# Loading adj, the first two xT chunks and the first x chunk through ScalarE's queue

## The chip, the cores and the metric

One Trainium2 chip, all 8 NeuronCores. The batch of 128 is dealt over the cores, 16 graphs each, with no communication between them. The metric is the device time in microseconds of the slowest core. A core has five engines with instruction streams of their own: TensorE (PE), VectorE (DVE), ScalarE (ACT), GpSimd (POOL) and SyncE (SP, which here only starts DMAs). DMAs that SP or ScalarE starts run on the core's 16 DMA engines.

## The reference, cut to what matters

```python
def gat_heads(x, adj, W, a):                       # x [B,N,F], W [H,F,O], a [H,2O]
    Wh = einsum('bnf,hfo->bhno', x, W)
    f1 = einsum('bhno,ho->bhn', Wh, a[:, :O])
    f2 = einsum('bhno,ho->bhn', Wh, a[:, O:])
    e = leaky_relu(f1[:, :, :, None] + f2[:, :, None, :], 0.01)
    attn = softmax(where(adj > 0, e, -1e9), axis=-1)
    return einsum('bhnm,bhmo->bhno', attn, Wh)

h = elu(gat_heads(x, adj, W_heads, a_heads))       # 4 heads of 256
h = transpose(h, (0, 2, 1, 3)).reshape(B, N, -1)
out = elu(gat_heads(h, adj, W_out, a_out))         # 1 head of 256
y = relu(out @ w1 + b1) @ w2 + b2 + out
x = layernorm(x + layernorm(y) * gamma + beta)
```

x is (128, 64, 256) float32, adj (64, 64), W_heads (4, 256, 256), W_out (1024, 256). All is float32. The large products are made of high and low float32r parts, three matmuls each.

## The kernel before

Each core works on 16 graphs of 64 nodes: 8 tiles of 128 rows, two to a chunk, 4 chunks. The program is written out by hand, one instruction stream for each engine, with semaphores between them, and every stream runs strictly in its written order.

The input x comes three times, laid out differently by the host: `x_nodes` (node by node, into `x_sb`, which is called place_x in the profile; each chunk is loaded twice, into partitions 0 to 63 and 64 to 127), `x_cols` (columns on partitions, into `xT`, place_xT in the profile) and `x_rows` (into `xr`, for the residual).

The first stage, which the change touches:

- TensorE and VectorE fold the attention vectors into the weights. For heads 0 and 1 VectorE does it from `W_raw` (place_W; `score_weights_v`, line 616), for heads 2 and 3 TensorE does it from `Wt_sb` (place_Wt; `score_weights`, line 946). `score_w_copy` (line 624) brings the latter to `score_w`. These need W0, W1 and Wt, which SP loads first.
- `score_terms(c)` (line 958) multiplies `score_w` with chunk c of `xT`. It waits for `s_xt[0]`, `s_xt[1]`, or `s_xt[2]` for both later chunks. `f_copy` (line 634) copies the terms, `spread_f2` (line 642 on VectorE, 253 on GpSimd) spreads them, `score_spread(u)` (lines 991 and 992) makes the scores with the mask of adj, which VectorE's `mask` (lines 602 and 604) builds.
- `scores_1` and `shift_1` (lines 649 to 667) on VectorE, `exp_1` (line 380) on ScalarE, `softmax_1` (lines 673 to 679) on VectorE, `att_transpose` (line 1000) on TensorE make the attention weights, unit by unit (units 0 and 1 are one tile each, 2 to 4 two tiles each).
- `x_high(c)` on ScalarE (a copy, recorded on line 350 as all copies are) and `x_low(c)` on GpSimd (line 247) split chunk c of `x_sb`; `w_high(h)` and `w_low(h)` (line 235) split head h of W. `pt_high(u)` copies transposed weights from PSUM to `att1T`, `attend` (line 1018) multiplies them with x, `worow_copy` and `wo_columns` (line 978) prepare two more columns of W_out from `wo_rows` (line 968, which reads `Wot_sb`, place_Wot).

ScalarE's order at the start is w_high(0), w_high(1), x_high(0), w_high(2), w_high(3), exp_1(0), worow_copy(0), exp_1(1), x_high(1), pt_high(0), pt_high(1), worow_copy(1), the first y_high. x_high(1) waits for both halves of x chunk 1. GpSimd's order is w_low(0), w_low(1), x_low(0), spread_late_f2(2), w_low(2), w_low(3), x_low(1).

All loads are issued by SP, in the order of the listing (lines 198 to 218). It waits on nothing for them.

## Time and profile before

| | us |
|---|---|
| median of 3 runs | 137.02 |
| lowest and highest run | 134.68 and 137.69 |
| span of the profiled execution, slowest core | 133.5 |
| span of the profiled execution, fastest core | 130.0 |

| engine | busy us (share of the span) |
|---|---|
| TensorE | 108.8 (82%) |
| VectorE | 95.4 (71%) |
| ScalarE | 73.9 (55%) |
| GpSimd | 64.5 (48%) |

The profiled execution has a span of 133.5 us from the first to the last instruction on its slowest core, core 1; what lies around it isn't in the span. Over the whole span TensorE is busiest, but the shares differ by stage: in the third to the sixth of 40 slices (7 to 20 us) it is busy for 3 to 6 tenths of the time, in the ninth (27 to 30 us) for less than one tenth, and from the fourteenth on nearly always. The DMA engines are busy from the second to the thirteenth slice.

### The profile page before, as it was taken

Reading aid. Unit: us, or ns where it says so; the run is one execution under the profiler, and the core shown is the slowest. Engines: PE = TensorE matmul, PEld = TensorE weight load, DVE = VectorE, ACT = ScalarE, POOL = GpSimd, SP = SyncE. Lnnn points to the kernel's source line nnn. Section 1 sums busy time; section 2 is a strip of 40 time slices with the busy share of each in tenths; the row PEclk is TensorE's granted clock in tenths of the full one; section 3 lists DMA queues with packets and bytes.
Section 4 is the critical chain, followed back from the end, with each engine's and each line's share of the span. In section 5 each row is a group of like instructions: output and inputs, shape, how many; then the busy total and the mean of one; then the engine's idle time right before and its main releaser. Section 6 shows DMA issues by size and latency. Waiting matters only on the chain.

```text
span 133.5 us, 1984 instructions; the slowest of 8 cores (130.0 to 133.5 us)
## 1 busy us (share of the span) xinstructions
PE 108.8 (82%) x684; PEld 91.7 (69%) x684; DVE 95.4 (71%) x236; ACT 73.9 (55%) x140; POOL 64.5 (48%) x55
## 2 busy tenths in 40 slices
PE   3836559909697999998999999999997999999400
PEld 1146554402394999986999999999996899687300
DVE  5055206996678975999899943599983488989990
ACT  3021003150839899987988697876669924734000
POOL 2033003780796967999954211690252772224540
PEclk9999999995959999999999999999999999999985
DMA  0899999988997000000000000000020000020004
GB/s 8 168 266 285 123 237 312 221 172 206 218 214 192 32 0 0 5 2 0 0 0 5 0 0 0 0 5 0 0 81 0 0 5 2 0 79 0 0 0 157
DMA packets 5083, 10.00 MB, mean 75 GB/s; under 512 B 721, under 2 KB 3025, under 8 KB 4818
## 3 DMA queue, kind: packets, MB, share of 16 engines
q1 hardware_dynamic: 5074, 9.88, 30.7%
q8 instruction: 5, 0.08, 0.3%
q14 instruction: 4, 0.03, 0.1%
HBM read 8.83 MB, written 1.05 MB: 74 GB/s over the span
## 4 chain that ended last, share of the span: by engine, by line
PE 24%; DVE 19%; issue 16%; SPq 13%; DMA 10%; ACT 8%; POOL 6%; DVEq 0%; POOLq 0%; ACTq 0%
DMA place_x<-in_x_nodes 10%; SPq L193 6%; PE ps L927 5%; PE ps L928 4%; PE ps L929 4%; PE ps L1018 4%; POOL h_lo L267 3%; SPq L196 3%; DVE xr L809 2%; ACT x_hi L350 2%; DVE st L751 2%; DVE xr L796 2%; DVE diag L706 2%; DVE place_Wot L786 2%; POOL place_x L276 1%
## 5 line engine op out<-in xcount | busy, mean ns | idle before, releaser
L267 POOL TENSOR_TENSOR h_lo<-h_full,h_hi 128x512 fp32r<-128x512 f32 x16 | 20.4, 1289 | 16.5 <-ACT h_hi L350 16.5
L927 PE MATMUL ps<-Y_hi,W_hi 128*128 128x256 f32 x64 | 19.0, 297 | 1.0 <-DVE Y_lo L695 0.8
L927 PE MATMUL ps<-Wo_hi,h_hi 128*128 128x258 f32 x64 | 19.6, 306 | 0.0
L928 PE MATMUL ps<-Wo_lo,h_hi 128*128 128x258 f32 x64 | 18.1, 283 | 0.0
L929 PE MATMUL ps<-Wo_hi,h_lo 128*128 128x258 f32 x64 | 18.1, 282 | 0.0
L929 PE MATMUL ps<-Y_hi,W_lo 128*128 128x256 f32 x64 | 18.0, 282 | 0.0
L928 PE MATMUL ps<-Y_lo,W_hi 128*128 128x256 f32 x64 | 18.0, 281 | 0.0
L700 DVE SCALAR_TENSOR_TENSOR h_full<-h_full,ps 128x512 f32<-128x512 f32 x16 | 10.8, 685 | 9.4 <-ACT h_full L413 9.4
L247 POOL TENSOR_TENSOR x_lo<-place_x,x_hi 128x1024 fp32r<-128x1024 f32 x4 | 9.5, 2394 | 15.2 <-PE ps L992 10.6
L927 PEld LDWEIGHTS ps<-Y_hi,W_hi 128*128 128x128 f32 x64 | 12.1, 188 | 2.3 <-issue 1.9
L350 ACT ACTIVATE x_hi<-place_x 128x1024 fp32r<-128x1024 f32 x4 | 4.1, 1056 | 15.0 <-DMA place_x<-in_x_nodes 15.0
L927 PEld LDWEIGHTS ps<-Wo_hi,h_hi 128*128 128x128 f32 x64 | 12.1, 189 | 0.3
L928 PEld LDWEIGHTS ps<-Y_lo,W_hi 128*128 128x128 f32 x64 | 12.1, 188 | 0.3 <-issue 0.2
L928 PEld LDWEIGHTS ps<-Wo_lo,h_hi 128*128 128x128 f32 x64 | 12.2, 190 | 0.1
L929 PEld LDWEIGHTS ps<-Wo_hi,h_lo 128*128 128x128 f32 x64 | 12.1, 189 | 0.0
L929 PEld LDWEIGHTS ps<-Y_hi,W_lo 128*128 128x128 f32 x64 | 12.1, 188 | 0.0
L413 ACT ACTIVATE h_full<-h_full,ones 128x512 f32<-128x512 f32 x16 | 11.4, 722 | 0.4
L408 ACT ACTIVATE h_full<-ps 128x512 f32<-128x512 f32 x16 | 9.4, 596 | 3.8 <-PE ps L929 3.4
L350 ACT ACTIVATE Y_hi<-ps 128x1024 fp32r<-128x1024 f32 (+1 forms) x10 | 8.4, 854 | 3.8 <-PE ps L1018 2.5
L350 ACT ACTIVATE h_hi<-h_full 128x512 fp32r<-128x512 f32 x16 | 9.8, 624 | 0.8 <-DVE h_full L700 0.7
L292 POOL TENSOR_TENSOR rs<-ve,half 128x2 f32<-128x2 f32 (+1 forms) x5 | 3.6, 719 | 13.1 <-DVE ve L761 13.1
L958 PEld LDWEIGHTS ps<-score_w,place_xT 128*128 128x128 f32 x32 | 5.5, 259 | 6.2 <-DMA place_xT<-in_x_cols 3.1
(110 smaller groups left out, 282.1 us busy)
## 6 DMA issues: line engine op xcount, KB each, us to landing
place_x<-in_x_nodes SPq DMA_DIRECT2D x8, 256.0 KB, 13.5
place_W<-in_W SPq DMA_DIRECT2D x4, 256.0 KB, 12.5
place_Wot<-in_W_out_t SPq DMA_DIRECT2D x1, 1024.0 KB, 10.6
place_Wo<-in_W_out SPq DMA_DIRECT2D x1, 1024.0 KB, 20.4
xr<-in_x_rows SPq DMA_DIRECT2D x1, 1024.0 KB, 13.5
out<-xr SPq DMA_DIRECT2D x3, 256.0 KB, 2.5
place_Wt<-in_W_t SPq DMA_DIRECT2D x1, 512.0 KB, 6.3
place_xT<-in_x_cols SPq DMA_DIRECT2D x2, 256.0 KB, 10.9
```

The costliest lines, as they stand in the source:

```text
L193: sp.dma_start(x_sb[d * N:(d + 1) * N, c * G:(c + 1) * G], x_nodes[:, c * G:(c + 1) * G]).then_inc(s_x[c], 16)
L247: g_.tensor_sub(x_lo[:, c % 2], x_sb[:, c * G:(c + 1) * G], x_hi[:, c % 2].bitcast(F32)).then_inc(xsplit_lo, 1)
L267: g_.tensor_sub(h_lo[:, h], h_full[:, h], h_hi[:, h].bitcast(F32)).then_inc(h_lo_s, 1)
L350: return s_.activation(dst, src, ACT.Copy)
L408: s_.activation(h_full[:, h], ps[:, h], ACT.Exp).then_inc(h_exp, 1)
L413: s_.activation(h_full[:, h], h_full[:, h], ACT.Relu, bias=ones[:, 0:1], scale=-1.0).then_inc(h_min, 1)
L700: v_.scalar_tensor_tensor(h_full[:, h], h_full[:, h], -1.0, ps[:, h], ALU.mult, ALU.max).then_inc(h_elu, 1)
L927: mm(place, a_hi, b_hi, start=first and i == 0, stop=False)
L928: mm(place, a_hi, b_lo, start=False, stop=False)
L929: ins = mm(place, a_lo, b_hi, start=False, stop=last and i == n - 1)
L958: ins = mm(ps[:, TERM_BANKS[c], k:k + HD * 2], xT[:, c, ft, t * P:(t + 1) * P], score_w[:, ft], start=ft == 0, stop=ft == FT - 1)
L1018: ins = mm(place, xs[:, c % 2, 2 * t + b, ft * P:(ft + 1) * P], att1T[:, (c * T + t) % (2 * T), :, n], start=i == 0, stop=i == 1)
```

## The change

Five DMA starts leave SP's stream and stand at the head of ScalarE's, ahead of `w_high(0)`, in another order: adj, xT chunk 0, the two halves of x chunk 0, xT chunk 1. All the other loads stay on SP in the order that they had. Semaphores, buffers, and the instructions of the other engines are the same.

```diff
             load_w(0)
             sp.dma_start(Wt_sb, W_t).then_inc(s_wt, 16)
             load_w(1)
-            sp.dma_start(xT[:, 0], x_cols[:, 0]).then_inc(s_xt[0], 16)
-            sp.dma_start(adj_sb, adj2).then_inc(s_adj, 16)
             sp.dma_start(Wot_sb, W_out_t).then_inc(s_wot, 16)
-            sp.dma_start(xT[:, 1], x_cols[:, 1]).then_inc(s_xt[1], 16)
-            load_x(0)
             sp.dma_start(xT[:, 2:], x_cols[:, 2:]).then_inc(s_xt[2], 16)
             load_w(2)
             load_w(3)
...
+            act.dma_start(adj_sb, adj2).then_inc(s_adj, 16)
+            act.dma_start(xT[:, 0], x_cols[:, 0]).then_inc(s_xt[0], 16)
+            for d in range(2):
+                act.dma_start(x_sb[d * N:(d + 1) * N, 0:G], x_nodes[:, 0:G]).then_inc(s_x[0], 16)
+            act.dma_start(xT[:, 1], x_cols[:, 1]).then_inc(s_xt[1], 16)
             w_high(0)
             w_high(1)
             x_high(0)
```

SP's stream from its first load to W3, before (place_W is W, place_Wt and place_Wot the transposed weights, place_Wo W_out):

```order
L198 DMA a_row_sb<-in_a_row 1x1024
L199 DMA small_sb<-in_small 128x22
L196 DMA place_W<-in_W 128x2x256
L201 DMA place_Wt<-in_W_t 128x1024
L196 DMA place_W<-in_W 128x2x256
L203 DMA place_xT<-in_x_cols 128x512
L204 DMA adj_sb<-in_adj 128x64
L205 DMA place_Wot<-in_W_out_t 128x2048
L206 DMA place_xT<-in_x_cols 128x512
L193 DMA place_x<-in_x_nodes 64x1024 x2
L208 DMA place_xT<-in_x_cols 128x1024
L196 DMA place_W<-in_W 128x2x256 x2
```

After W1, SP's stream goes on like this in the changed kernel, down to x chunk 1:

```order
L203 DMA place_Wot<-in_W_out_t 128x2048
L204 DMA place_xT<-in_x_cols 128x1024
L196 DMA place_W<-in_W 128x2x256 x2
L207 DMA place_Wo<-in_W_out 128x8x256
L193 DMA place_x<-in_x_nodes 64x1024 x2
```

W_out_t now follows W1 at once, and x chunk 1 has ten DMAs ahead of it on SP instead of fifteen.

ScalarE's stream from its start, before:

```order
L350 ACT_TABLE_LOAD
L350 ACTIVATE W_hi<-place_W 128x2x256 x2
L350 ACTIVATE x_hi<-place_x 128x1024
L350 ACTIVATE W_hi<-place_W 128x2x256 x2
L380 ACTIVATE place_Wt<-place_Wt 128x256
```

and in the changed kernel:

```order
L462 DMA adj_sb<-in_adj 128x64
L463 DMA place_xT<-in_x_cols 128x512
L465 DMA place_x<-in_x_nodes 64x1024 x2
L466 DMA place_xT<-in_x_cols 128x512
L346 ACT_TABLE_LOAD
L346 ACTIVATE W_hi<-place_W 128x2x256 x2
L346 ACTIVATE x_hi<-place_x 128x1024
```

The five DMA starts stand ahead of the table load, and the rest of the stream has its order of before.

## Rows read from the trace of the kernel before

**Rows 1.** Spans and mean granted TensorE clock of three cores.

```profile
core 1: 133.5 us, clock 0.957
...
core 3: 130.7 us, clock 0.949
...
core 7: 130.0 us, clock 0.969
```

**Rows 2.** Chain that ended last, core 1, up to 41 us: start us, us, what.

```profile
12.10 7.28 SPq L193
...
19.42 13.77 DMA place_x<-in_x_nodes
```

**Rows 3.** Timeline, ScalarE, core 1: start, us, engine, line, operation [idle before <-releaser].

```profile
0.74 1.28 ACT L350 ACT_TABLE_LOAD   x1 [0.74 <-PEq L1289]
...
7.30 0.63 ACT L350 ACTIVATE W_hi<-place_W 128x512 fp32r<-128x512 f32 x1 [5.28 <-DMA place_W<-in_W]
...
21.21 1.06 ACT L350 ACTIVATE x_hi<-place_x 128x1024 fp32r<-128x1024 f32 x1 [10.84 <-DMA place_x<-in_x_nodes]
...
27.30 0.63 ACT L350 ACTIVATE W_hi<-place_W 128x512 fp32r<-128x512 f32 x1 [0.36 <-DMA place_W<-in_W]
...
33.21 1.06 ACT L350 ACTIVATE x_hi<-place_x 128x1024 fp32r<-128x1024 f32 x1 [4.16 <-DMA place_x<-in_x_nodes]
...
34.17 1.57 ACT L350 ACTIVATE att1T<-ps 64x256 fp32r<-64x256 f32 x4
```

**Rows 4.** Timeline, ScalarE, core 3: its second x_hi.

```profile
28.90 1.06 ACT L350 ACTIVATE x_hi<-place_x 128x1024 fp32r<-128x1024 f32 x1 [2.41 <-DMA place_x<-in_x_nodes]
```

**Rows 5.** Timeline, TensorE, VectorE and GpSimd, core 1.

```profile
8.71 3.54 PE L946 MATMUL ps<-small_sb,place_Wt 128*128 128x2 f32 x16 [2.67 <-DMA place_Wt<-in_W_t]
...
13.40 1.87 PE L958 MATMUL ps<-score_w,place_xT 128*128 128x8 f32 x8 [1.16 <-DVE score_w L624]
...
18.30 1.87 PE L958 MATMUL ps<-score_w,place_xT 128*128 128x8 f32 x8 [3.02 <-DMA place_xT<-in_x_cols]
...
22.34 2.36 POOL L247 TENSOR_TENSOR x_lo<-place_x,x_hi 128x1024 fp32r<-128x1024 f32 x1 [10.63 <-PE ps L992]
22.42 2.30 DVE L663 SCALAR_TENSOR_TENSOR ml<-mx 128x4 f32<-128x4 f32 x1
...
27.03 0.15 DVE L663 SCALAR_TENSOR_TENSOR ml<-mx 128x4 f32<-128x4 f32 x1
...
32.47 0.69 PE L1000 MATMUL ps<-ident,place_Wt 128*128 128x128 f32 x2
```

**Rows 6.** Windows, core 1, the last row core 3: engines, clock, DMA share, GB/s.

```profile
2.00:3.00 1.00, 0.71 (x1) 0.50 (x2) 0.91 (x1) 0.02 (x1) 0.00 (x0) 1.00 0.09 11
3.00:4.00 1.00, 1.00 (x2) 0.33 (x1) 0.00 (x0) 0.00 (x0) 0.00 (x0) 1.00 0.46 125
...
4.00:33.20 29.20, 19.07 (x63) 10.94 (x62) 15.50 (x44) 4.69 (x8) 8.61 (x6) 0.94 0.95 222
...
38.00:40.00 2.00, 2.00 (x11) 2.00 (x11) 1.09 (x4) 1.20 (x2) 2.00 (x3) 0.50 1.03 212
...
4.00:28.90 24.90, 18.25 (x62) 10.70 (x60) 14.80 (x43) 4.87 (x8) 8.77 (x6) 0.99 0.97 240
```

**Rows 7.** Timeline, SP's queue, core 1: the DMA issues that the change moves.

```profile
3.47 0.58 SPq L203 DMA_DIRECT2D place_xT<-in_x_cols  x1
4.10 0.43 SPq L204 DMA_DIRECT2D adj_sb<-in_adj  x1
...
5.14 0.54 SPq L206 DMA_DIRECT2D place_xT<-in_x_cols  x1
5.72 1.43 SPq L193 DMA_DIRECT2D place_x<-in_x_nodes  x2
```

**Rows 8.** DMA issues of the page: KB each, us to landing.

```profile
place_x<-in_x_nodes SPq DMA_DIRECT2D x8, 256.0 KB, 13.5
...
place_xT<-in_x_cols SPq DMA_DIRECT2D x2, 256.0 KB, 10.9
```

## The prediction

> **What bounds the kernel now.** I read the spans of the cores first: core 1 is the slowest with 133.5 us, core 7 the fastest with 130.0 [rows 1]. Then the chain that ended last, cut at the first matmuls of the attention: from 12.10 us on it holds a single transfer, the second half of x chunk 1. Its issue takes 7.28 us, which I read as a queue without room, and it lands 13.77 us later [rows 2]. The timeline of ScalarE shows who waits: x_high(1) starts at 33.21 after 4.16 us of idleness that this transfer ends, and `pt_high(0)`, which stands behind it in ScalarE's order, starts at 34.17 [rows 3]. Behind it come the low parts on VectorE, the second `worow_copy`, the columns of W_out and the first attend. Before that the same engine waited 10.84 us for x chunk 0, until 21.21, and got the last weight head (W3) at 27.30 [rows 3].
>
> All eight cores show an idle ScalarE ended by the same transfer in front of the second x_hi; the earliest is core 3 at 28.90, the latest core 1 at 33.21 [rows 3, 4]. The spans follow: core 3 has 130.7 us, core 1 133.5 [rows 1]. So the kernel's start is bound by the landing of x chunk 1, and 100 us of other work follow it.
>
> What bounds that landing is not the issue but the data ahead of it. Between 4.00 and 33.20 us the sixteen DMA engines are busy 0.95 of the time, at 222 GB/s [rows 6]. Everything that the program loads ahead of x chunk 1 is ahead of it in the one queue, in order. Where there is room is at the very start: the DMA share is 0.09 from 2.00 to 3.00 us and 0.46 from 3.00 to 4.00 [rows 6].
>
> **What the change does, part by part.**
>
> *SP's queue loses five DMAs.* They take SP 0.58 us (xT chunk 0), 0.43 (adj), 0.54 (xT chunk 1) and 1.43 (two of x) [rows 7], together 2.98 us of issuing. Every later load is issued some 3 us earlier, and x chunk 1's halves stand for a shorter time in front of a full queue. This is worth nothing: the second half lay 13.77 us between issue and landing [rows 2], so 3 us of earlier issue only make it lie longer. The cover is gone only if x chunk 1 would land within 3 us of its issue.
>
> *ScalarE gets five DMAs at the head of its stream,* ahead of its table load and of w_high(0). I take SP's durations for them, as no row shows ScalarE issuing: 2.98 us. The table load now runs from 0.74 for 1.28 us and w_high(0) starts at 7.30 when W0 lands [rows 3]. With the issuing in front the load would end at 0.74 + 2.98 + 1.28 = 5.0 us, 2.3 us before 7.30. Cost 0. At twice the price an issue (6.0 us) the load would end at 8.0 and w_high(0) would be 0.7 us late; behind that stand only W_lo(0) on GpSimd and x_high(0), whose reader is at 37 us. Still 0.
>
> *The data of the two queues now mix.* The moved ones are x chunk 0 (two of 256 KB), two xT chunks (256 KB each) [rows 8] and adj (32 KB by its shape), 1,056 KB. They no longer stand behind W0, Wt, W1 (and for xT chunk 1 and x chunk 0 behind W_out_t, 1 MB) but beside them. Both can't be early. At about the mean rate, 222 GB/s [rows 6], 1,056 KB are 4.8 us. If the two queues share evenly, the moved loads are all there at about 12 us, and Wt and W1 are late by up to 4.8 us:
> - Wt lands at 8.71 and `score_weights` runs 3.54 us on it, to 12.25 [rows 5]. At worst it lands at 13.5 and this ends at 17.1.
> - `score_terms(0)` starts at 13.40 now, and `score_terms(1)` waits 3.02 us for xT chunk 1 and starts at 18.30 [rows 5]. In the changed kernel xT chunk 1 is long there, and the second follows the first at once: 17.1 + 0.3 for the copy + 1.87 = 19.2 at worst; with Wt late by half of it (2.4 us) 16.8. Against 18.30 that is +0.9 to -1.5 us; I take -0.3.
> - x_low(0) on GpSimd moves from 22.34 to about 15. There it stands over VectorE's small `ml` operation, which takes 2.30 us instead of 0.15 while the two run together [rows 5] (the same operation of the next unit has the 0.15). That stall leaves the score chain, up to 2.1 us, or comes to lie on the spreads ahead of it, 0. I take 1.
>
> So the score chain is about 1.3 us earlier, between 3.6 earlier and 0.9 later. What is it worth? exp_1(0) stands behind w_high(3), at 27.30, in ScalarE's order [rows 3]; and everything stands behind x chunk 1. The second transpose of the score chain is finished at 32.47 + 0.69 = 33.16 [rows 5], and its copy by ScalarE comes at 34.17 + 0.79 = 34.96 [rows 3]: 1.8 us of slack. A chain 1.3 us earlier waits longer, one 0.9 us later is still in time. Worth 0.
>
> *x chunk 1, W2 and W3.* The bytes ahead of each are the same in both kernels, only dealt over two queues. What can change is how early the engines are full. Unused from 2 to 4 us are 0.91 + 0.54 = 1.45 us of all sixteen engines [rows 6]. The second queue's first large load is issued at about 0.74 + 0.43, the first of SP's at 1.56 behind two small ones, so part of this room is filled. Bounds: 0, if the first bytes come no earlier, and 1.45. I take the middle, 0.7 us. The landing of x chunk 1 goes from 33.2 to 32.5 and everything behind it moves along.
>
> On the landing a row and a rule can be weighed. The row: 0.95 of the DMA time is used already, so a second queue has little to win [rows 6]. The Trainium skill (DMA: Bandwidth & Descriptors, section "Issuing engines are not separate DMA queues") says that transfers started from different engines run on the same 16 DMA engines, and that starting them on several saves only the time to start them. By it the sum would be 0 where mine is -0.7; this is rival D below.
>
> **Sum.** 0 (issue) + 0 (ScalarE) + 0 (score chain) - 0.7 (landing) = -0.7 us against the profiled execution, 133.5 to 132.8 us of span. The median of the runs is 137.02, 3.5 us more than this span; what lies around the span doesn't change, so I set the same step against it: 136.3.
>
> **Rivals.**
>
> *B, faster: two queues lift the landing, not only its start.* For it: core 3 moves the same bytes at 240 GB/s and has x chunk 1 at 28.90, where core 1 has 222 and 33.21 [rows 3, 4, 6]; the rate isn't at a ceiling on core 1, and a share of 0.95 counts time in packets, not bytes. If the mixed queues bring core 1 to core 3's rate, its span goes to core 3's 130.7, 2.8 us less, and with the filled start 3.5: 133.5 us. The score chain wouldn't hold it back, as W3 is earlier too and the 2.30 us stall is gone. Against it: after some 12 us ScalarE's queue is empty, and two thirds of the way to the landing run as before.
>
> *C, slower: the first weights starve.* The moved loads all go ahead of Wt, at the rate of the start, 125 GB/s [rows 6]: 1,056 KB take 8.4 us, Wt lands at 17.1, `score_weights` ends at 20.7, the second score terms start at 22.8, 4.5 us late, and after the 1.8 us of slack 2.7 us remain: 139.7. That is the point from which it is slower by 2%: Wt at 17.1 or later. Against it: SP's W0 is issued at about the time of ScalarE's second DMA, and the rate doesn't stay at 125 GB/s for 8 us. In a sentence of its own: the Trainium skill (the same page, section "Queues, rings and completion order") has each DMA engine go round between its queues packet by packet, by which neither starves.
>
> *D, nothing moves.* The bytes ahead of x chunk 1 are the same and the start isn't filled earlier: 137.0. It is the lower end of my step.
>
> *The clock beside all of them.* TensorE is granted half its clock (1.2 of 2.4 GHz) in 38.00:40.00 [rows 6], where the first attends run, because it had waited for x chunk 1 before. With earlier scores it idles longer in front of that landing. One more such stretch costs up to 1.7 us, on one core or another; that is part of my range, not a case.
>
> **How the numbers follow.** My forecast 0.52, D 0.13, B 0.25, C 0.10. The runs of the kernel before spread over 134.68 to 137.69, and about 2% (2.7 us) is what a measurement of this kernel tells from no change. Forecast and D lie within it (a tail of 0.02 of them beyond 2% faster), B outside on the fast side, C on the slow. So faster 0.27, same 0.63, slower 0.10. The range goes down to B's 133.5 less half a us, as its rate isn't bounded by core 3's, and up to D plus the clock's 1.7 less 0.2: 133.0 to 138.5. C is left out.
>
> **What would show it.** The second x_hi on core 1 at 32 to 33 us, still behind an idle ScalarE ended by the x nodes: forecast; at 30 or less: B. The x_hi of chunk 0 at 12 to 15 us instead of 21.21, `score_terms(1)` right behind `score_terms(0)`, and Wt 1 to 5 us later: the mixing. A DMA share of 0.09 and 0.46 in the third and fourth microsecond that stays: D. A wait of the second transpose in front of pt_high(1): C. The `ml` operation at 0.15 us instead of 2.30: the moved x_low(0). The forecast is wrong if the rate between 4 and 33 us changes by more than 3%, since each 3% are 0.9 us of landing.

## The result, and the profile of the changed kernel

| | before | after |
|---|---|---|
| median of 4 runs each, us | 136.05 | 139.24 |
| lowest and highest run | 134.68 and 137.69 | 139.09 and 141.40 |
| after / before | | 1.0274 [1.0185, 1.0364] |
| span of the profiled execution, slowest core | 133.5 (core 1) | 137.5 (core 7) |
| mean span of the 8 cores in it | 131.6 | 133.9 |

The changed kernel is slower, by 3.2 us of the median, where no difference was forecast (136.3, range 133.0 to 138.5). Its profiled run took 139.31 us with a slowest core of 137.5, so 1.8 us lie around the span. A program on all eight cores has a second, slower state, so a ratio with an interval is formed from undisturbed runs alone; where no interval stands (the mask ahead of the sums, and the last three experiments, beside which the kernel before had no undisturbed run) the medians of all runs stand side by side, which is weaker evidence. The helpers of the changed kernel have other line numbers: on TensorE and VectorE one more than before (L625 is the old L624), on ScalarE, GpSimd and for SP's weight loads mostly four less (L346 is L350, L243 is L247).

The cores, to be read with [rows 1]:

```profile
core 0: 134.7 us, clock 0.985
...
core 6: 130.0 us, clock 0.975
core 7: 137.5 us, clock 0.950
```

The page of the changed kernel, busy time of the engines and the second queue (packets, MB, share of time):

```profile
PE 110.4 (80%) x684; PEld 93.0 (68%) x684; DVE 98.2 (71%) x236; ACT 74.2 (54%) x140; POOL 63.9 (46%) x55
...
q10 hardware_dynamic: 592, 1.08, 3.5%
```

A second queue, q10, now carries 1.08 MB, which are the five moved loads. VectorE's busy time grew from 95.4 to 98.2 us although it executes the same instructions: some of them take longer. The chain that ended last has changed its start. Before, it was a long piece of SP's issuing and the landing of x chunk 1 [rows 2]. Now it is (start us, us, what, core 7):

```profile
2.87 12.90 DMA place_W<-in_W
...
17.85 2.50 DVE mask_b L605
...
32.55 2.53 DVE place_Wt L680
...
35.12 0.69 PE ps L1001 x2
```

It begins with the landing of W1, runs through VectorE's sums on W1 (`diag`), the mask and the copy of the folded weights, and then through the score chain without one wait for a transfer. Two VectorE operations in it are longer than 2 us: `mask_b` with 2.50, and the division in the second unit's softmax, L680, with 2.53. Shorter stalls lie between them, further down.

The timelines of the same core show what runs beside them. VectorE and GpSimd at the first place:

```profile
15.79 0.42 DVE L617 CUSTOM_DVE_ANT_0 diag<-place_W,ps 128x256 f32<-128x256 f32 x1 [4.09 <-DMA place_W<-in_W]
...
17.16 0.65 DVE L603 TENSOR_SCALAR mask<-adj_sb 128x64 f32<-128x64 int32 x1
17.85 2.50 DVE L605 TENSOR_SCALAR mask_b<-mask 128x512 bf16<-128x512 f32 x1
20.27 0.15 DVE L625 COPY score_w<-ps 128x8 f32<-128x8 f32 x1
```

```profile
16.50 1.27 POOL L231 TENSOR_TENSOR W_lo<-place_W,W_hi 128x512 fp32r<-128x512 f32 x1 [4.27 <-ACT W_hi L346]
17.72 2.34 POOL L243 TENSOR_TENSOR x_lo<-place_x,x_hi 128x1024 fp32r<-128x1024 f32 x1
```

x_low(0) starts at 17.72, `mask_b` 0.13 us behind it, and ends 0.3 us behind its end. All eight cores show this same 2.50. In the kernel before `mask_b` takes 0.43 us. The Trainium skill (SBUF — State Buffer, section "Who interferes with whom") says that the two engines share a pair of ports, that a tensor_scalar on VectorE or one with two inputs in SBUF can need them, and that the one that starts second stands still for the whole instruction of the other. The trace agrees: 0.43 becomes 2.50 behind a GpSimd operation of 2.34.

This stall isn't new. In the kernel before, x_low(0) runs beside the softmax of the first unit on all eight cores and turns an operation of 0.15 us into one of 1.5 to 2.3 (`ml` on core 1, 2.30 [rows 5], and on core 0, line 653 on the others). What is new is that it stands ahead of the copy to `score_w`, and no longer behind it.

At the second place (VectorE, then GpSimd):

```profile
31.55 0.43 DVE L680 TENSOR_TENSOR place_Wt<-place_Wt,z 128x256 f32<-128x256 f32 x1
...
32.55 2.52 DVE L680 TENSOR_TENSOR place_Wt<-place_Wt,z 128x256 f32<-128x256 f32 x1
```

```profile
32.45 2.34 POOL L243 TENSOR_TENSOR x_lo<-place_x,x_hi 128x1024 fp32r<-128x1024 f32 x1 [3.41 <-ACT x_hi L346]
```

The same operation takes 0.43 for unit 0 and 2.52 for unit 1, which x_low(1) has got in front of by 0.10 us. That happens on cores 1, 2, 4 and 7. There the two transposes are 3.1 us apart; they are 2.41 apart on core 1 before, and 1.3 us apart in kernels further down without the stall, where they follow each other freely.

Between the two places VectorE meets GpSimd's shorter operations, the low parts of W2 and W3 among them:

```profile
27.87 1.45 DVE L668 TENSOR_TENSOR place_Wt<-place_Wt,ml 128x256 f32<-128x256 f32 x1
```

```profile
26.30 2.74 POOL L231 TENSOR_TENSOR W_lo<-place_W,W_hi 128x512 fp32r<-128x512 f32 x2
```

L668 takes 0.42 us for the second unit, and 1.45 here. Against the shortest duration of the same operation in these traces, VectorE's work from the mask to the second division is stretched by 4.2 to 5.0 us on the cores of the kernel before, by 5.1 on four cores of the changed kernel, and by 7.2 on the four with the second long stall.

ScalarE of core 7, to be read with [rows 3]:

```profile
0.75 0.39 ACTq L462 DMA_DIRECT2D adj_sb<-in_adj  x1
1.17 0.45 ACTq L463 DMA_DIRECT2D place_xT<-in_x_cols  x1
1.66 1.19 ACTq L465 DMA_DIRECT2D place_x<-in_x_nodes  x2
2.88 0.59 ACTq L466 DMA_DIRECT2D place_xT<-in_x_cols  x1
3.50 1.28 ACT L346 ACT_TABLE_LOAD   x1 [3.50 <-issue]
10.25 0.63 ACT L346 ACTIVATE W_hi<-place_W 128x512 fp32r<-128x512 f32 x1 [5.46 <-DMA place_W<-in_W]
15.79 0.63 ACT L346 ACTIVATE W_hi<-place_W 128x512 fp32r<-128x512 f32 x1 [4.92 <-DMA place_W<-in_W]
16.33 1.04 ACT L346 ACTIVATE x_hi<-place_x 128x1024 fp32r<-128x1024 f32 x1
...
31.33 1.04 ACT L346 ACTIVATE x_hi<-place_x 128x1024 fp32r<-128x1024 f32 x1
```

The issuing is cheap and hidden. But W0 lands at 10.25 and W1 at 15.79, where `w_high(0)` began at 7.30 [rows 3], and the second x_hi, which waited for its transfer for 2.0 to 4.8 us on all eight cores before, waits for nothing on five cores and for 0.2 to 0.4 us on cores 0, 3 and 5: what is late now is the score chain that stands ahead of it. TensorE shows the same (to be read with [rows 5]):

```profile
13.41 3.54 PE L947 MATMUL ps<-small_sb,place_Wt 128*128 128x2 f32 x16 [7.22 <-DMA place_Wt<-in_W_t]
20.48 3.58 PE L959 MATMUL ps<-score_w,place_xT 128*128 128x8 f32 x16 [3.52 <-DVE score_w L625]
```

`score_weights` has ended by 16.95, and TensorE then waits 3.52 us for VectorE's copy of its result.

The way of the delay, on the slowest core of each kernel and as the mean over the eight cores of the profiled executions (start times, us):

| | slowest: before, after, difference | mean: before, after, difference |
|---|---|---|
| VectorE's sums on W1 | 9.74, 15.79, +6.0 | 9.9, 14.9, +5.0 |
| copy to `score_w` | 13.19, 20.27, +7.1 | 12.6, 19.4, +6.8 |
| second transpose | 32.47, 35.12, +2.7 | 30.2, 33.4, +3.2 |
| first attend | 37.10, 40.28, +3.2 | 34.9, 37.4, +2.5 |
| first head product | 42.55, 45.73, +3.2 | 40.1, 42.4, +2.3 |
| span | 133.5, 137.5, +4.0 | 131.6, 133.9, +2.3 |

From the first head product on nothing happens: the span less its start is 90.9 to 92.2 us on the eight cores before and 91.0 to 92.1 after. Of the 6.8 us by which the copy is late, 3.6 are caught up on the way to the transposes, since the second `score_terms` no longer waits for xT chunk 1 (one piece of sixteen matmuls above, two pieces with 3.02 us of waiting in [rows 5]) and since x_low(0)'s stall, which is counted in the 6.8 us now, stood behind the copy before (`ml` of the first unit takes 1.22 us in VectorE's timeline, 2.30 in [rows 5]).

### The profile page after: what moved, and what is told of

It reads as the page before. It is cut to its first block, busy times and chain, and to the rows that moved or that the text cites. A ratio compares the mean times of both kernels' runs of the same rounds, so it can differ in the third digit from the quotient of the medians.

```text
span 137.5 us, 1984 instructions; the slowest of 8 cores (130.0 to 137.5 us)
## 1 busy us (share of the span) xinstructions
PE 110.4 (80%) x684; PEld 93.0 (68%) x684; DVE 98.2 (71%) x236; ACT 74.2 (54%) x140; POOL 63.9 (46%) x55
## 3 DMA queue, kind: packets, MB, share of 16 engines
q10 hardware_dynamic: 592, 1.08, 3.5%
## 4 chain that ended last, share of the span: by engine, by line
DVE 32%; PE 29%; issue 15%; DMA 9%; POOL 6%; ACT 5%; SPq 1%; DVEq 0%; POOLq 0%; ACTq 0%
DMA place_W<-in_W 9%; PE ps L1019 4%; PE ps L959 4%; PE ps L928 4%; PE ps L929 3%; PE ps L930 3%; DVE place_Wt L680 3%; POOL h_lo L263 3%; DVE xr L810 2%; PE ps L993 2%; DVE st L752 2%; DVE xr L797 2%; DVE place_Wot L787 2%; DVE mask_b L605 2%; DVE diag L707 2%
## 5 line engine op out<-in xcount | busy, mean ns | idle before, releaser
L928 PE MATMUL ps<-Wo_hi,h_hi 128*128 128x258 f32 x64 | 19.4, 303 | 0.0
L231 POOL TENSOR_TENSOR W_lo<-place_W,W_hi 128x512 fp32r<-128x512 f32 x4 | 5.3, 1329 | 13.8 <-ACT W_hi L346 13.8
L346 ACT ACTIVATE Y_hi<-ps 128x1024 fp32r<-128x1024 f32 (+1 forms) x10 | 8.4, 854 | 5.4 <-PE ps L1019 3.8
L243 POOL TENSOR_TENSOR x_lo<-place_x,x_hi 128x1024 fp32r<-128x1024 f32 x4 | 9.5, 2384 | 3.4 <-ACT x_hi L346 3.4
L617 DVE CUSTOM_DVE_ANT_0 diag<-place_W,ps 128x256 f32<-128x256 f32 x8 | 2.9, 418 | 11.4 <-DMA place_W<-in_W 11.4
L346 ACT ACTIVATE W_hi<-place_W 128x512 fp32r<-128x512 f32 x4 | 2.5, 630 | 15.0 <-DMA place_W<-in_W 15.0
L959 PEld LDWEIGHTS ps<-score_w,place_xT 128*128 128x128 f32 x32 | 6.2, 295 | 6.4 <-DVE score_w L625 3.6
```

Source lines behind the costliest of these rows:

```text
L231: g_.tensor_sub(W_lo[:, :, h], W_raw[:, :, h], W_hi[:, :, h].bitcast(F32)).then_inc(wsplit_lo, 1)
L243: g_.tensor_sub(x_lo[:, c % 2], x_sb[:, c * G:(c + 1) * G], x_hi[:, c % 2].bitcast(F32)).then_inc(xsplit_lo, 1)
L346: return s_.activation(dst, src, ACT.Copy)
L928: mm(place, a_hi, b_hi, start=first and i == 0, stop=False)
L959: ins = mm(ps[:, TERM_BANKS[c], k:k + HD * 2], xT[:, c, ft, t * P:(t + 1) * P], score_w[:, ft], start=ft == 0, stop=ft == FT - 1)
```

## The experiments

The question was first whether the second queue or the order of the data makes W1 late, then which piece of the delay costs, as most of it is caught up. All ratios are to the kernel before, measured beside it.

### The same order in one queue

```diff
+            sp.dma_start(adj_sb, adj2).then_inc(s_adj, 16)
             load_w(0)
+            sp.dma_start(xT[:, 0], x_cols[:, 0]).then_inc(s_xt[0], 16)
+            (first half of x chunk 0)
             sp.dma_start(Wt_sb, W_t).then_inc(s_wt, 16)
+            (second half of x chunk 0)
+            sp.dma_start(xT[:, 1], x_cols[:, 1]).then_inc(s_xt[1], 16)
             load_w(1)
```

> Theory O (the order of the data): in the changed kernel the second ScalarE queue puts 1,056 KB of x and adj among the first weights, so that W1 lands at 15.8 us instead of 9.7, and all of the score chain is late. Here SP's single queue gets the same data in about that mixed order: adj, W0, xT chunk 0, half of x chunk 0, Wt, the other half, xT chunk 1, W1, W_out_t. If O holds, W1 lands at 14 to 18 us on the slowest core and the time is 1.5 to 3.5% above the kernel before. Rival Q (the second queue itself costs, by how the engines change between two rings): the one queue keeps its rate, and though W1 is late the x loads are early and the time lies within 1% of the kernel before.

Measured: 140.45 us, 1.038 [1.0321, 1.0439]. The order is close to the one in which the changed kernel's loads landed, not the same. VectorE and GpSimd of its slowest core, core 0:

```profile
16.48 0.42 DVE L617 CUSTOM_DVE_ANT_0 diag<-place_W,ps 128x256 f32<-128x256 f32 x1 [9.12 <-DMA place_W<-in_W]
...
18.54 2.49 DVE L605 TENSOR_SCALAR mask_b<-mask 128x512 bf16<-128x512 f32 x1
```

```profile
18.41 2.34 POOL L248 TENSOR_TENSOR x_lo<-place_x,x_hi 128x1024 fp32r<-128x1024 f32 x1
```

With every load on SP the loss is there, and so are both its signs: W1 at 14.2 to 17.2 on the eight cores, and `mask_b` at 2.5 on all. The order of the data is enough, the second queue isn't needed. The Trainium skill (DMA: Bandwidth & Descriptors, section "Issuing engines are not separate DMA queues") says that transfers of all issuing engines interleave on the same 16 DMA engines. This pair of kernels agrees, as the first weights are late with one queue (W1 at 15.5 us in the mean) as with two (14.9).

### ScalarE's loads behind W1

```diff
-            (the five DMA starts)
             w_high(0)
             w_high(1)
+            (the five DMA starts)
             x_high(0)
```

> The changed kernel, but ScalarE starts its five DMAs only behind w_high(1), that is once W0 and W1 have landed. Theory O: W0, Wt and W1 land as in the kernel before (W1 at 9 to 11 us), xT chunk 0 some 3 to 5 us behind them, the score chain is at most 2 us later than before and inside the slack before x chunk 1: time within 1.5% of the kernel before. Rival Q: two queues are still at work from 10 us on, the rate falls in that stretch too, and the time stays 2% or more above the kernel before.

Measured: 145.74 us, 1.0776 [1.0718, 1.0833], where at most 1.5% over the kernel before were expected, or 2% and more by the rival. W1 is as early as before, 8.8 to 11.1. But what is issued late lands late, even the 32 KB of adj. ScalarE on core 3, the slowest, and the row for adj among its DMA issues (KB, us to landing, which are 1.8 in the changed kernel):

```profile
27.08 1.06 ACT L346 ACTIVATE x_hi<-place_x 128x1024 fp32r<-128x1024 f32 x1 [17.36 <-DMA place_x<-in_x_nodes]
```

```profile
adj_sb<-in_adj ACTq DMA_DIRECT2D x1, 32.0 KB, 11.6
```

adj is issued at 9.10 and VectorE's mask waits for it until 20.73. SP's queue held some 3 MB by then (W_out_t, xT of the later chunks, W2, W3, W_out and part of x chunk 1, by their sizes and the rate), and 32 KB of the other queue didn't pass them. Beside rival C I cited the Trainium skill (DMA: Bandwidth & Descriptors, section "Queues, rings and completion order"), by which each DMA engine goes round between its queues packet by packet. The trace doesn't bear out what I drew from it, that no queue starves: in this run a small transfer lands as if it stood at the end of the other queue.

### The mask ahead of the sums

```diff
             setup()
+            mask()
             score_weights_v(0)
             score_weights_v(1)
-            mask()
             score_w_copy()
```

on the changed kernel.

> The changed kernel with VectorE's mask() moved ahead of both score_weights_v. In the changed kernel mask_b took 2.50 us instead of 0.43 while x_low(0) ran on GpSimd, on the chain behind the late W1. Rival K (the collision of VectorE with x_low(0) is most of the loss): the 3.1 us of mask leave the chain and the time falls to within 1% of the kernel before. Theory O: the copy of score_w comes at 17.4 instead of 20.3 us, but W1 is still at 15 to 18 us, where it was 9.7; the time falls by 1 to 2.5 us against the changed kernel and stays 0.5 to 2% above the kernel before.

Measured: 135.84 us, median of 10 runs (133.68 to 137.23), with the kernel before at 135.77 in 19 runs of the same set (133.07 to 139.41). No interval was formed, but the loss of 3.2 us is gone. VectorE, core 7:

```profile
3.87 0.43 DVE L605 TENSOR_SCALAR mask_b<-mask 128x512 bf16<-128x512 f32 x1
...
18.04 0.17 DVE L625 COPY score_w<-ps 128x8 f32<-128x8 f32 x1 [0.94 <-PE ps L947]
```

This is the run that decides that the mask's place counts. W1 is as late as in the changed kernel (14.2 to 18.0 on the eight cores), and the time is that of before. Ahead of the copy there is no mask and no stall of x_low(0) any more: x_low(0) now runs while VectorE waits for the score terms. The second transpose, 33.4 in the mean after, is at 30.9, and the second x_hi waits for its transfer again, for 2.4 to 5.1 us on seven of eight cores. On these seven x_low(1) comes too late for the softmax, so the second stall is gone too, and this run alone doesn't separate the two.

Nor does it show that late weights cost nothing. The copy is at 17.8 in the mean, 5.2 us later than before, and the transpose 0.7 us. Part of what is caught up is that x_low(0)'s stall, which the kernel before has in its softmax on every core, is gone: the stretch of VectorE's work is 2.8 us in the mean here and 4.5 before. What late weights cost with the stalls left alone is shown further down, under x_high(1).

### x chunk 0 back on SP

```diff
             sp.dma_start(Wot_sb, W_out_t).then_inc(s_wot, 16)
+            load_x(0)
...
-            for d in range(2):
-                act.dma_start(x_sb[d * N:(d + 1) * N, 0:G], x_nodes[:, 0:G]).then_inc(s_x[0], 16)
```

> The changed kernel with x chunk 0 back on SP behind W_out_t; ScalarE keeps adj and two xT chunks, 544 KB instead of 1,056. Theory O: half the data among the first weights, W1 at about 12.5 us instead of 15.8, x_low(0) late enough to leave mask_b at 0.43 us, so the score chain is some 5 us earlier than in the changed kernel, and x chunk 1 binds again: time within 1% of the kernel before. Rival Q: the second queue is there from the start, the time stays 1.5% or more above the kernel before.

Measured: 135.82 us, 1.0013 [0.9960, 1.0065]. With half of the moved bytes W1 comes at 11.3 to 15.6, and since x_high(0) comes much later, `mask_b` is back at 0.43 and x_low(0) strikes the softmax again, as before. adj and the two xT chunks on ScalarE's queue neither win nor lose.

### x_low(0) later on GpSimd

```diff
             w_low(1)
-            x_low(0)
             spread_late_f2(2)
+            x_low(0)
```

> The changed kernel with GpSimd's x_low(0) moved behind spread_late_f2(2), so that it can't run while VectorE makes the mask; the mask itself stays behind the late W1. Theory K (the collision mask_b with x_low(0), 2.1 us on all eight cores, is the part that matters): mask_b takes 0.43 us, the score chain is 2.1 us earlier, the time is 1.5 to 2.5 us below the changed kernel, within 1% of the kernel before. Rival L (the lateness of W1 alone, some 6 us, is enough): the time falls by less than 1 us and stays 1.5% or more above the kernel before.

Measured: 139.09 us, 1.0227 [1.0149, 1.0304]. I had expected the loss to go, and this is where rival L had it. VectorE and GpSimd, core 7:

```profile
17.86 0.43 DVE L605 TENSOR_SCALAR mask_b<-mask 128x512 bf16<-128x512 f32 x1
...
24.55 2.30 DVE L664 SCALAR_TENSOR_TENSOR ml<-mx 128x4 f32<-128x4 f32 x1
...
31.93 2.52 DVE L680 TENSOR_TENSOR place_Wt<-place_Wt,z 128x256 f32<-128x256 f32 x1
```

```profile
24.23 2.60 POOL L243 TENSOR_TENSOR x_lo<-place_x,x_hi 128x1024 fp32r<-128x1024 f32 x1
```

`mask_b` is at 0.43 on every core and the copy 2.2 us earlier in the mean (17.2), but x_low(0) now strikes `ml` on all eight cores, as it did in the kernel before [rows 5], and the second stall has stayed on three. The stall has moved along one and the same chain. In the run with the mask ahead it meets a VectorE that mostly waits.

### x chunk 1 ahead of W_out, and with it the mask and W1

Three kernels ask whether the landing of x chunk 1 is worth anything, as my prediction had it: the first is the kernel before with

```diff
-            sp.dma_start(Wo_raw[:, :, 0:O], W_out).then_inc(s_wo, 16)
             load_x(1)
+            sp.dma_start(Wo_raw[:, :, 0:O], W_out).then_inc(s_wo, 16)
```

> The kernel before with x chunk 1 loaded ahead of W_out (1 MB) in SP's queue. If the landing of x chunk 1 is what bounds the kernel before (the reading behind the prediction), it lands some 4 us earlier, the second x_hi no longer waits for it, and the time falls by the slack of the score chain, 1 to 2.5 us: 0.983 to 0.993 of the kernel before. Rival: W_out, now 2 us later, is needed at 40 us by wo_high(0); if it is late the gain is lost and the ratio is 1.00.

the second the changed kernel with this and with the mask ahead of the sums,

> The changed kernel with VectorE's mask first and x chunk 1 ahead of W_out in SP's queue. With the mask first the changed kernel was at the time of the kernel before, and ScalarE waited again for x chunk 1 by 2 to 5 us on seven of eight cores. If both bounds are real they add up: x chunk 1 lands at 26 to 29 us, and the time is 1 to 3 us below the kernel before (0.978 to 0.993). Rival: W1 at 15 to 18 us binds as soon as x chunk 1 doesn't; then the ratio is 0.995 to 1.01.

and the third the second with ScalarE's queue in another order:

```diff
             act.dma_start(adj_sb, adj2).then_inc(s_adj, 16)
+            act.dma_start(W_raw[:, :, 1], W[:, :, 1]).then_inc(s_w[1], 16)
             act.dma_start(xT[:, 0], x_cols[:, 0]).then_inc(s_xt[0], 16)
+            act.dma_start(xT[:, 1], x_cols[:, 1]).then_inc(s_xt[1], 16)
             (x chunk 0)
-            act.dma_start(xT[:, 1], x_cols[:, 1]).then_inc(s_xt[1], 16)
```

> As the run before it (mask first, x chunk 1 ahead of W_out), and ScalarE's queue carries adj, W1, the two xT chunks, and x chunk 0 last, so that W0 and W1 move side by side at the head of the two queues. Theory O: W1 lands at 7 to 10 us, Wt at about 11, xT chunk 1 before 14: the score chain is 3 to 5 us earlier than in the run before it, and the time is 1 to 2 us below that run if the score chain binds there. Rival Q (two queues cost by themselves): no gain over it.

Measured: 137.18 us, 1.0013 [0.9854, 1.0173]; 136.23 us, 1.0015 [0.9906, 1.0123]; 135.99 us, 1.0005 [0.9917, 1.0093]. None gains, against my expectations of 1 to 2.5 us for the first, 1 to 3 for the second, and 1 to 2 more for the third; the interval of the first reaches from 1.5% faster to 1.7% slower. The first's slowest core, core 0 (ScalarE, GpSimd, VectorE, TensorE):

```profile
29.14 1.04 ACT L350 ACTIVATE x_hi<-place_x 128x1024 fp32r<-128x1024 f32 x1
```

```profile
30.26 2.34 POOL L247 TENSOR_TENSOR x_lo<-place_x,x_hi 128x1024 fp32r<-128x1024 f32 x1 [2.36 <-ACT x_hi L350]
```

```profile
30.36 2.52 DVE L679 TENSOR_TENSOR place_Wt<-place_Wt,z 128x256 f32<-128x256 f32 x1
```

```profile
29.84 0.44 PE L1000 MATMUL ps<-ident,place_Wt 128*128 128x128 f32 x2 [3.18 <-DVE place_Wt L679]
32.94 0.69 PE L1000 MATMUL ps<-ident,place_Wt 128*128 128x128 f32 x2 [0.90 <-DVE place_Wt L679]
```

The transfer is in time now (the second x_hi waits for nothing on seven cores), and exactly so x_low(1) gets in front of the division: the transposes stand 3.1 us apart. The second stall shows on seven of eight cores in each of the three. In the third, W1 lands at 8.9 in the mean, earlier than before. The wait for x chunk 1 had a use: it kept x_low(1) out of the softmax.

### x_high(1) behind the first attention units

So x_low(1) was moved itself, through the copy that it waits for:

```diff
             exp_1(1)
-            x_high(1)
             pt_high(0)
             pt_high(1)
             worow_copy(1)
+            x_high(1)
```

on the kernel before, on the kernel with x chunk 1 ahead of W_out, on the changed kernel, and on the changed kernel with x_low(0) later:

> The kernel before with x_high(1) on ScalarE moved behind worow_copy(1), so that the wait for x chunk 1 no longer stands in front of pt_high(0). If that landing bounds the kernel before, the first attend on a core like core 1 starts 1 to 2 us earlier and x_low(1) runs some 2 us later, past the softmax of unit 1: ratio 0.98 to 0.993. If the score chain binds anyway (x chunk 1 ahead of W_out brought nothing): ratio 0.997 to 1.005.

> x chunk 1 ahead of W_out and x_high(1) behind worow_copy(1). In the run with the first alone, x chunk 1 was no longer waited for, but x_low(1) on GpSimd then started 0.1 us ahead of VectorE's last product of the softmax of unit 1 (e times 1/z), which took 2.52 us instead of 0.42 and held the second transpose back by 1.8 us. Theory K (that collision gave back the gain): here the product takes 0.42 us, the two transposes lie 1.3 us apart, not 3.1, and the time is 1.5 to 2.5 us below the kernel before (0.981 to 0.99). Rival: W3's landing and the score terms bind: ratio 1.00.

> The changed kernel with x_high(1) behind worow_copy(1): the second collision (x_low(1) with the softmax of unit 1, 2.1 us, on the four slower cores 1, 2, 4 and 7 of the trace) is gone, the first (x_low(0) with the mask, 2.1 us, on all eight) stays. Theory K: 1.5 to 2.5 us below the changed kernel, ratio to the kernel before 1.005 to 1.015. Rival L (only the late W1 counts): 1.02 or more.

> The changed kernel with both collisions removed: x_low(0) behind spread_late_f2(2), x_high(1) behind worow_copy(1). W1 is still late, at 13 to 18 us, and the mask still stands behind it. Theory K: the time is at the kernel before (0.99 to 1.005), since without the first alone it was at 1.023 and the second then struck six of eight cores. Rival L: 1.015 or more.

Measured, in this order: 136.17 us, 1.0049 [1.0000, 1.0098]; 136.22 us, 0.9934 [0.9859, 1.0009]; 136.72 us, 1.0117 [0.9999, 1.0235]; 137.38 us, 1.0102 [1.0006, 1.0198]. On the changed kernel this one line brings the ratio from 1.0274 to 1.0117, with `mask_b` still at 2.50 on all cores; the two were measured beside different runs of the kernel before, and their intervals overlap. In its profile the first head product stands at 40.6 in the mean instead of 42.4.

The last run had been meant to have no collision, and it has one. Its slowest core, core 6 (VectorE, then GpSimd):

```profile
24.93 2.31 DVE L664 SCALAR_TENSOR_TENSOR ml<-mx 128x4 f32<-128x4 f32 x1
```

```profile
24.61 2.60 POOL L243 TENSOR_TENSOR x_lo<-place_x,x_hi 128x1024 fp32r<-128x1024 f32 x1
```

`ml` takes 2.30 us on all eight cores, behind x_low(0), as in the run with x_low(0) later alone. So 1.0102, where 0.99 to 1.005 was expected, isn't the time without the stalls. It is the price of the late weights with the stalls of the kernel before: the first of the four runs has the same place for x_high(1), and VectorE is stretched by 4.5 us in the mean of both. Between these two kernels W1 goes from 9.5 to 14.9, the copy from 12.4 to 17.3, the second transpose from 29.2 to 32.3 and the first head product from 38.4 to 41.2 (means over the cores, us), and the median from 136.17 to 137.38. So late weights with the mask behind them do cost, by the profiles 2.8 us at the first head product; by time the intervals of the two ratios overlap.

On the kernel before, x_high(1) behind gives nothing by time, though its profile shows the first head product at 38.4 in the mean instead of 40.1. With x chunk 1 ahead of W_out as well no collision of x_low(1) is left, and 0.9934 misses the expected 0.981 to 0.99: that this collision had given a gain back isn't confirmed by the time.

### The parts of x ahead of W1, and the mask ahead with x_high(1) behind

The last three are the changed kernel with x_high(0) and x_low(0) ahead of W1's parts,

```diff
             w_high(0)
-            w_high(1)
             x_high(0)
+            w_high(1)
```

(and the same for w_low(1) and x_low(0)),

> The changed kernel with the split of x chunk 0 ahead of that of W1: x_high(0) ahead of w_high(1) on ScalarE, x_low(0) ahead of w_low(1) on GpSimd. x chunk 0 is there at about 12 us, so x_low(0) runs while VectorE waits for W1. Theory K (VectorE held for 2.1 us on the chain is what costs, wherever it falls): mask_b takes 0.43 us and no operation of the scores is stretched by x_low(0) later; the second transpose comes 2 us earlier than in the changed kernel, and the time is 1.5 to 2.5 us below it: 1.007 to 1.017 of the kernel before. Theory L (the lateness of W1 as such): 1.02 or more, as when x_low(0) was moved behind spread_late_f2(2).

the changed kernel with the mask ahead of the sums and x_high(1) behind `worow_copy(1)`,

> The changed kernel with the mask first and x_high(1) behind worow_copy(1). With the mask first alone the time was that of the kernel before, ScalarE waiting 2 to 5 us for x chunk 1 on seven of eight cores. Theory: that wait then stands behind pt_high and no longer holds the first attend: 1.5 to 3 us below the kernel before (0.978 to 0.989). Rival: as in the kernel before, where the same edit brought nothing (1.005), the score chain binds right behind it, and the ratio is 0.995 to 1.005.

and the kernel with W1 on ScalarE's queue with x_high(1) behind:

> W1 in ScalarE's queue behind adj, x chunk 0 last in it, mask first, x chunk 1 ahead of W_out, and now x_high(1) behind worow_copy(1). Without the last edit the second transpose lay 3.1 us behind the first on seven of eight cores, because x_low(1) held VectorE. Theory K: the two lie 1.3 to 2.4 us apart, the first attend starts 1 to 2.5 us earlier, ratio 0.983 to 0.993. Rival: 1.00, if TensorE's clock at half takes it back.

Measured: 136.06 us (135.18 to 137.13), 134.10 us (133.64 to 134.46) and 135.53 us (134.48 to 136.52), four runs each, with the kernel before at 136.41 (seven runs, 135.06 to 138.36). No intervals were formed. Expected were 1.007 to 1.017 of the kernel before for the first, 0.978 to 0.989 for the second, 0.983 to 0.993 for the third; the medians give 0.997, 0.983 and 0.994. In the first the parts of x use VectorE's idle time, `mask_b` is 0.43 on four cores and 1.4 on the others, where it meets w_low(1), and the time is that of before. The second is the best of the study: its slowest run is faster than the fastest run of the kernel before beside it. By the medians it is 1.7% faster than those, and 1.0 to 1.7% faster than the kernel before in each of the other sets of runs (135.46 to 136.35). Core 1, its slowest (VectorE, GpSimd, TensorE):

```profile
3.02 0.43 DVE L605 TENSOR_SCALAR mask_b<-mask 128x512 bf16<-128x512 f32 x1
...
19.93 0.17 DVE L625 COPY score_w<-ps 128x8 f32<-128x8 f32 x1 [0.95 <-PE ps L947]
...
28.31 1.22 DVE L664 SCALAR_TENSOR_TENSOR ml<-mx 128x4 f32<-128x4 f32 x1
...
31.56 0.43 DVE L680 TENSOR_TENSOR place_Wt<-place_Wt,z 128x256 f32<-128x256 f32 x1
```

```profile
35.40 2.73 POOL L243 TENSOR_TENSOR x_lo<-place_x,x_hi 128x1024 fp32r<-128x1024 f32 x1 [5.89 <-ACT x_hi L346]
```

```profile
31.04 0.44 PE L1001 MATMUL ps<-ident,place_Wt 128*128 128x128 f32 x2
32.36 0.44 PE L1001 MATMUL ps<-ident,place_Wt 128*128 128x128 f32 x2
```

Its copy to `score_w` stands at 19.93, as late as in the changed kernel. No stall of an x_low is in the softmax, only short ones as that of `ml` above (2.6 us in all in the mean, 4.5 in the kernel before), the transposes are 1.3 us apart, and the second x_low comes when the first attends run. The two edits together, in us, with the kernel before as measured beside each:

| mask | x_high(1) ahead of pt_high(0) | x_high(1) behind worow_copy(1) |
|---|---|---|
| behind the sums | 139.24 (136.05), the changed kernel | 136.72 (135.46) |
| ahead of the sums | 135.84 (135.77) | 134.10 (136.41) |

The mask can stand there only because adj lands early, and no run has adj alone at the head of SP's queue. How much of this gain needs the second queue, or the other four loads on it, is open.

## Why the prediction was wrong

**The issuing.** Right. ScalarE issues the five loads in 0.39, 0.45, 1.19 and 0.59 us, 2.62 in all where 2.98 were taken, its table load ends at 4.78 (5.0), and W_hi waits another 5.46 us for W0.

**The filled start.** Right in that the start is fuller, but by less than I took, and no worth of it is shown. The third and fourth microsecond had a DMA share of 0.09 and 0.46 [rows 6]; core 7 after:

```profile
2.00:3.00 1.00, 0.56 (x1) 0.50 (x2) 0.91 (x1) 0.00 (x0) 0.00 (x0) 1.00 0.51 79
3.00:4.00 1.00, 1.00 (x2) 0.33 (x1) 0.00 (x0) 0.50 (x1) 0.00 (x0) 1.00 0.79 203
```

But core 1 of before was the emptiest: over the eight cores the mean share from 2 to 4 us goes only from 0.47 to 0.57. The rate from 4 to 28 us is 240 GB/s before and 239 after in the mean, which speaks against B. The landing of x chunk 1 can be read where the second x_hi waits for it. It does on cores 0, 3 and 5 of the changed kernel, at 33.68, 30.83 and 28.89, against 29.29, 28.90 and 29.79 before. With the same loads it is 1.4 us later than before in the mean of seven cores when the mask is first, and 1.2 us earlier in the mean of six when the parts of x go ahead of W1's. An earlier landing by 0.7 us is not shown; these profiled executions scatter by more than that.

**The lateness of Wt.** The size was right: I gave 13.5 at worst, and "this ends at 17.1", and the slowest core has 13.41 for Wt and 16.95 for the end of `score_weights`. The wrong part is the sentence behind it: "17.1 + 0.3 for the copy + 1.87 = 19.2 at worst". The copy came at 20.27, not at 17.2.

**The step that failed: the score chain, "between 3.6 earlier and 0.9 later", taken as 1.3 earlier.** I followed one of two inputs of `score_w_copy`. On VectorE four sums on W1 and the mask stand ahead of it, and W1 is as late as Wt. From 15.79 the four sums take 1.4 us, the mask 0.65, `mask_b` 2.50: the copy is 7.1 us later on the slowest core, the last `score_terms` 4.0 us later than its 18.30, against the 0.9 of my bound. The listing of VectorE's order had the sums and the mask; that the mask would be stretched needed the place of x_low(0) as well.

**The stall that "leaves the score chain (up to 2.1 us) or comes to lie on the spreads ahead of it, 0".** It did neither. x_low(0) stands behind w_low(1) on GpSimd, and x_high(0) behind w_high(1) on ScalarE, so it came with W1, at 17.72 on core 7, and not at 15 as I had put it. At that moment VectorE is on the mask of the same chain. The stall has the same 2.1 us and another victim; it stayed on the chain. [Rows 5] held what was needed to price this: an operation of 0.15 that takes 2.30, ended with GpSimd's.

**What bounds the kernel: "the landing of x chunk 1", with 1.8 us of slack for the score chain.** Half right. All eight ScalarEs did wait for it, but removing that wait (1.0013, x chunk 1 ahead of W_out) gives nothing. x_low(1) then holds up the softmax by 2.1 us, but with this out of the way too the ratio is 0.9934 [0.9859, 1.0009], so the collision is at most a part of the reason, and the rest is open. The two paths were closer than a wait of 4.16 us made them look. In the changed kernel the second transpose is 2.7 us later on the slowest core and uses up the slack, and the second stall is a part of this delay, not something beside it.

**Rival C** gave 139.7 us, and 139.24 was measured; its name (the first weights starve) fits, its mechanism only in part, so that the number is luck. Its point of decision, Wt at 17.1 or later, is refuted: Wt came at 11.5 to 15.7 on the eight cores and the kernel is 2.7% slower. The weights are late, but by 5 us and not by 8.4, and the path goes through W1 and the mask. B and D both lie on the wrong side. That C had 0.10 came from asking only when Wt lands.

**The setting against the median.** I set the step against 137.02 as if 3.5 us lay around the span. The profiled run has 1.8 us there, and the median of before with one run more is 136.05. Set against these the forecast would have been 1 us or more lower, farther from the result.

**The clock.** I allowed 1.7 us for one more stretch at half clock, without a working. The loss doesn't seem to come from there. Core 7 of after does run at half clock for most of the time from its second transpose to its first head product (mean 0.57 in this window):

```profile
34.00:46.00 12.00, 10.88 (x41) 7.57 (x42) 8.73 (x17) 5.29 (x11) 5.77 (x6) 0.57 0.60 138
```

But over all cores the time at half clock between 25 and 60 us, worked out from the windows' mean clock, is 7.9 us in the mean before and 4.4 after. Core 0 has 14 us of it before and none after, and is still 3.2 us longer (131.5 to 134.7). In the best kernel seven cores have none. Its share in that kernel's gain is not separated from the earlier transposes.

## What to carry to other kernels

When a load is made later, follow it to every instruction that stands behind its first user in the engine's order, and to all inputs of the next join; the join is as late as its latest input, plus everything queued ahead of it. When a load is made earlier, ask what it starts on a side engine and whom that holds up: here a subtraction on GpSimd that nobody waits for made VectorE's chain up to 2.1 us longer wherever it met it, and moving it along the same chain gained nothing. Two changes of order (the mask, which needs only adj, ahead of the late sums; the split of x behind the softmax) turned a kernel that was 2.7% slower into one that was faster than before. When an edit is meant to remove a stall, look in the trace whether it has gone or only moved. A second queue brings what is put on it forward at the expense of what isn't, so what is needed first must be issued first over both.

## What the runs showed that I had not expected

- The stall is as long as what is left of GpSimd's operation. Its 128x1024 subtraction of 2.34 us, started 0.10 to 0.13 us ahead, turns 0.43 us of VectorE into 2.50 (`mask_b`) and 2.52 (L680). Behind the 128x512 ones (1.27 us for W_lo) L668 takes 1.45 us instead of 0.42. VectorE operations that read PSUM (L651, 0.41 us) keep their time. A stall in which a VectorE operation is too long, and ends with one of GpSimd, can be read off any timeline.
- 32 KB issued behind some 3 MB of the other queue took 11.6 us to land, and 1.8 us when issued first.
- On the kernel before, x_high(1) behind the first attention units brings the first head product 1.7 us forward in the profiled execution, and the time doesn't move (1.0049). Two of its cores have 128.2 and 128.3 us with no half clock between 25 and 60 us, two have 133.2 and 133.5 with 14 us of it. The metric is the slowest core; whether the clock's draw among eight cores takes the gain away is open.
- The kernel before has such stalls on every core too, 4.5 us in the mean between the mask and the second division. The kernel with the smallest sum in the mean (2.6) is also the fastest, but the sum alone doesn't order the kernels: late weights with the same 4.5 us were 2.8 us later at the first head product.
